# Order of the first weights, values and masked rows in the preparation of a graph attention kernel

### Which function is being tuned?

```python
lQ = masked_x @ Wlq;  lK = x @ Wlk;  lV = x @ Wlv + blv        # x, masked_x: 4096 x 256
gQ = masked_x @ Wgq;  gK = x_bar @ Wgk;  gV = x_bar @ Wgv + bgv  # x_bar: mean of the rows of x
es = masked_x @ Wes;  eV = masked_x @ Wev + bev
local_scores = where(adj, lQ @ lK.T * scale, -1e9)              # 4096 x 4096
# softmax over [local_scores, gQ @ gK.T * scale, es], weights lV, gV, eV
res = le / denom @ lV + ge / denom * gV + ee / denom * eV
x_recon = maximum(res, masked_x)
out = layernorm(x + x_recon)
```

### What was edited?

The query and key weights are loaded ahead of the value weight. TensorE transposes both of them and multiplies them before it does any values; the two halves of the values of block 0 then stand on either side of the transposition of block 1. VectorE splits the value weight after it has copied the transposed query weight. ScalarE and VectorE split block 1 of x ahead of the value sums of block 0. At the end of the preparation VectorE turns and splits the masked rows ahead of the value sums of the last block. Two unused buffers move the addresses of some others.

```diff
+        sb("apart1", [P, 80], F32, prep)
         raw = {k: sb(f"raw_{k}", [P, C, D], F32, prep) for k in ("wlq", "wlk", "wlv")}
...
+        sb("apart2", [P, 96], F32, prep)
         wv_hi = sb("wv_hi", [P, C, D], F32R, prep)
...
             load_x(0, 0, 0)
-            sp.dma_start(raw["wlv"][:], rows_by_chunk(wlv)).then_inc(wv_loaded, 16)
             sp.dma_start(raw["wlq"][:], rows_by_chunk(wlq)).then_inc(wlq_loaded, 16)
             sp.dma_start(raw["wlk"][:], rows_by_chunk(wlk)).then_inc(wlk_loaded, 16)
+            sp.dma_start(raw["wlv"][:], rows_by_chunk(wlv)).then_inc(wv_loaded, 16)
             load_x(1, 1, 0)
...
             x_transpose(0, 0, 0)
-            pe.wait_ge(warmed, 1)
-            pe.wait_ge(prep_dve, DVE_WV)
-            values(0, 0, range(0, SUB // 2))
             pe.wait_ge(wlq_loaded, 16)
             transpose_weight(raw["wlq"], M_BANK).then_inc(prep_pe, 1)
             pe.wait_ge(wlk_loaded, 16)
             transpose_weight(raw["wlk"], M_BANK + 1).then_inc(prep_pe, 1)
-            values(0, 0, range(SUB // 2, SUB))
             pe.wait_ge(prep_dve, DVE_WT)
             pe.wait_ge(wk_copied, 1)
             for r in range(C):
...
                 last.then_inc(prep_pe, 1)
+            pe.wait_ge(warmed, 1)
+            pe.wait_ge(prep_dve, DVE_WV)
+            values(0, 0, range(0, SUB // 2))
             x_transpose(1, 1, 0)
+            values(0, 0, range(SUB // 2, SUB))
             pe.wait_ge(prep_dve, DVE_A)
             keys(0, 0)
...
                            ACT.Copy).then_inc(wk_copied, 1)
+            x_hi(1, 1)
             v_hi(0, 0)
-            x_hi(1, 1)
             k_hi(0, 0)
...
-            dve.wait_ge(wv_loaded, 16)
-            step(dve.tensor_copy(wv_hi[:], raw["wlv"][:]))
-            step(dve.tensor_tensor(wv_lo[:], raw["wlv"][:], wv_hi[:].bitcast(F32), ALU.subtract))
-            at(DVE_WV)
...
             step(dve.tensor_copy(wq_t[:], ps[:, M_BANK, :].rearrange(two, c=C)))
             at(DVE_WT)
+            dve.wait_ge(wv_loaded, 16)
+            step(dve.tensor_copy(wv_hi[:], raw["wlv"][:]))
+            step(dve.tensor_tensor(wv_lo[:], raw["wlv"][:], wv_hi[:].bitcast(F32), ALU.subtract))
+            at(DVE_WV)
...
             dve.wait_ge(b_loaded, 16)
+            x_lo(1, 1)
             v_add(0)
-            x_lo(1, 1)
             v_lo(0)
...
             at(DVE_MEAN)
-            v_add(BLOCKS - 1)
             turn_masked_x(0)
             split_masked_x(0, 0)
             split_masked_x(0, 1)
+            v_add(BLOCKS - 1)
             v_lo(BLOCKS - 1)
             k_lo(BLOCKS - 1)
...
-DVE_WV = 2
-DVE_WT = 3
+DVE_WT = 1
+DVE_WV = 3
```

### Where does the old version spend its time?

How to read it: one execution, slowest core, us unless ns; L and a number is a source line. 1 busy time by engine, 2 the same in 40 slices (tenths; PEclk the granted TensorE clock), 3 DMA queues, 4 the chain that set the end, 5 groups by cost and what they waited for, 6 DMA issues and landing times.

```text
span 809.6 us, 16990 instructions
## 1 busy us (share of the span) xinstructions
PE 797.9 (99%) x5214; PEld 721.2 (89%) x5214; DVE 646.7 (80%) x1382; ACT 339.0 (42%) x594; POOL 252.5 (31%) x295
## 2 busy tenths in 40 slices
PE   8999999999999999999999999999999999999997
PEld 7898899999999999999999999999999999999986
DVE  3778778888887878888887878888887878888876
ACT  2451533444444433444444433444444434444442
POOL 0003223333323333333323333332323333333321
PEclk9999999999999999999999999999999999999999
DMA  7212588687878898787888888787888888787863
GB/s 221 85 52 53 176 242 247 213 232 225 231 225 219 237 249 241 221 234 215 227 228 219 239 245 239 225 231 212 230 232 215 243 244 238 225 227 223 248 168 90
DMA packets 153685, 171.37 MB, mean 212 GB/s; under 512 B 46912, under 2 KB 129472, under 8 KB 153664
## 3 DMA queue, kind: packets, MB, share of 16 engines
q1 hardware_dynamic: 153664, 171.11, 75.1%
HBM read 101.32 MB, written 69.73 MB: 211 GB/s over the span
## 4 chain that ended last, share of the span: by engine, by line
PE 95%; DVE 3%; issue 1%; ACT 1%; POOL 0%; POOLq 0%; DVEq 0%; ACTq 0%
PE ps L502 31%; PE ps L503 31%; PE ps L504 31%; PE ps L524 1%; DVE turned L934 1%; DVE v_sum L820 0%; PE ps L516 0%; DVE score L903 0%; PE ps L618 0%; ACT val L692 0%; PE ps L591 0%; ACT score L727 0%; DVE pt_lo L941 0%; ACT xs_hi L687 0%; PE ps L510 0%
## 5 line engine op out<-in xcount | busy, mean ns | idle before, releaser
L442 POOL TENSOR_SCALAR score<-adj_in 128x1024 f32<-128x1024 uint8 x128 | 135.5, 1058 | 510.2 <-DVE pt_lo L941 407.2
L738 ACT ACTIVATE pt_hi<-score 128x512 fp32r<-128x512 f32 x250 | 157.7, 631 | 321.2 <-PE ps L504 313.4
L502 PE MATMUL ps<-val,pt_hi 128*128 128x256 f32 x1024 | 285.5, 279 | 1.2 <-DVE pt_lo L941 0.9
L503 PE MATMUL ps<-val,pt_hi 128*128 128x256 f32 x1024 | 282.9, 276 | 0.0
L504 PE MATMUL ps<-val,pt_lo 128*128 128x256 f32 x1024 | 282.8, 276 | 0.0
L903 DVE CUSTOM_DVE_ANT_0 score<-ps,score 128x512 f32<-128x512 f32 x256 | 173.8, 680 | 86.0 <-PE ps L504 83.2
L502 PEld LDWEIGHTS ps<-val,pt_hi 128*128 128x128 f32 x1024 | 192.3, 188 | 13.6 <-DVE pt_lo L941 3.2
L503 PEld LDWEIGHTS ps<-val,pt_hi 128*128 128x128 f32 x1024 | 192.4, 188 | 11.4
L504 PE MATMUL ps<-kt_hi,mt_lo 128*128 128x512 f32 x512 | 202.4, 395 | 0.0
L503 PE MATMUL ps<-kt_lo,mt_hi 128*128 128x512 f32 x512 | 202.4, 395 | 0.0
L502 PE MATMUL ps<-kt_hi,mt_hi 128*128 128x512 f32 x512 | 201.7, 394 | 0.2 <-DVE mt_lo L784 0.2
(11 more groups left out here) (98 smaller groups left out, 582.3 us busy)
## 6 DMA issues: line engine op xcount, KB each, us to landing
spare<-turned SPq DMA_DIRECT2D x125, 512.0 KB, 4.2
score<-spare SPq DMA_DIRECT2D x500, 128.0 KB, 3.8
adj_in<-in_adj_dram SPq DMA_DIRECT2D x64, 256.0 KB, 3.5
x_in<-in_x_dram SPq DMA_DIRECT2D x8, 512.0 KB, 3.8
m_in<-in_L_gnn_masked_x_dram SPq DMA_DIRECT2D x64, 64.0 KB, 2.9
fin_in<-in_L_gnn_masked_x_dram SPq DMA_DIRECT2D x32, 128.0 KB, 2.3
fin_in<-in_x_dram SPq DMA_DIRECT2D x32, 128.0 KB, 4.6
out_dram<-y SPq DMA_DIRECT2D x32, 128.0 KB, 3.1
```

What stands on the lines that cost most here:

```text
L442: gp.tensor_scalar(score[par][:, cols], adj_in[:, cols], -1.0, MASKED, ALU.add, ALU.mult).then_inc(bias_ready, 1)
L502: pe.matmul(o, w_hi, m_hi, start=start, stop=False, skip_group_check=True)
L503: pe.matmul(o, w_hi, m_lo, start=False, stop=False, skip_group_check=True)
L738: act.activation(by_squares(pt_hi[g % 2][:]), transposed(i, par, g, by_tensor_engine(i, par, g)), ACT.Copy).then_inc(pt_hi_ready, 1)
```

### How fast was the old version?

| | before |
|---|---|
| median of 3 runs | 810.85 us (810.45 to 811.66) |
| profiled execution | 811.36 us, span 809.6 us |
| TensorE (PE) busy | 797.9 us, 99% |
| VectorE (DVE) busy | 646.7 us, 80% |
| ScalarE (ACT) busy | 339.0 us, 42% |
| GpSimd (POOL) busy | 252.5 us, 31% |
| PE busy in 0 to 10 us, 10 to 20 us | 6.21 us, 9.76 us |
| granted TensorE clock in 0 to 10 us, 10 to 20 us, after | 0.96, 0.87, 1.00 of 2.4 GHz |

### What did the forecast say?

TensorE, busy 99%, bounds the kernel. The beginning gains 1.3 us with the slow stretch or 3.0 us without; the end adds a 1.3 us stall: 0 to 1.7 us gained, so 810.0 us, range 808.2 to 811.6.

### Did it help?

The kernel needs nearly the same time, 0.29% less.

The kernel after takes 808.71 us (median of 9 executions, 807.87 to 812.25); the kernel before, run beside it, takes 811.48 us (9 executions). The medians lie 2.8 us apart. The recorded ratio, which is not the quotient of the two medians, is 0.9971 with a 95% interval of 0.9961 to 0.9982: 0.29% faster.

The account below looks back on a forecast made before the run.

Parts of the forecast that it names:

- the first gap: At the beginning, TensorE idles 2.27 us for the low part of block 0; about 1.75 us were to stay idle.
- Idle time at the beginning: TensorE's waits for the low parts of blocks 0 and 1, 2.27 and 0.86 us; idle time to fall about 1.6 us.
- The slow clock: Some 3.4 us at half clock behind the 2.27 us wait, worth about 1.7 us; returns in a little over half the cases.
- The end of the preparation: Masked rows delay the last value sum and last low part of the keys; mean products and first bias stall 1.3 us.
- the strongest way to the other side: Half clock returns on the weight product, and the late bias delays the first tile's masks and exponentials: 812.6 us; slower 0.08.
- better case: Beginning without the half-clock stretch gains 3.0 us; with the stall before the mean products, 1.7 us gained in sum.

### Why was the prediction right in most steps and too small in its sum?

The forecast was 810.0 us with a range of 808.2 to 811.6 us, and most of the chance on a change within 0.2%. The time was 808.71 us, inside the range, and the change, 0.29%, beyond what was called likeliest (faster by over 0.2% had a chance of 0.28). That the time fell inside the range owes something to luck: counted from the 810.85 us that the prediction started from, the range allowed a gain of 2.65 us at most, and the medians side by side are 2.8 us apart.

- **Main cause.** The beginning of the preparation got shorter: the values of block 1 start at 18.14 instead of 21.65 us. Half of this is idle time of TensorE (3.37 to 1.61 us), and nearly all of the other half is a stretch at half clock that follows the first gap. Together with 0.6 us from the moved addresses behind that point, and 1.3 us lost at the end of the preparation, this makes the 2.9 us between the two traces. With the new order and without the two unused buffers the kernel took 809.41 against 811.42 us. With 20 useless transpositions put into that gap of the kernel before, and nothing else changed, the granted clock in 10 to 15 us rose from 0.74 to 1.00 and the values of block 1 started 1.68 us earlier.
- **Idle time at the beginning.** The prediction had the weight transpositions go into the first gap, the product of the weights wait for the copied query weight with 1.75 us left idle, and the gap of 0.86 us ahead of block 1 close. Measured: 0.53 us for the key weight's load and 1.08 us for the copy, together 1.61 us, and no wait ahead of block 1. The wait for the load is one that the prediction did not have. It cost nothing extra here, as in an execution where the load came in time the wait for the copy alone was 1.62 us, but in one where it came late the two waits were 2.0 and 0.8 us. With block 1 split late again, a wait of 1.25 us came back and the kernel took 810.17 us.
- **The slow clock: its chance mis-sized.** The price of the one slow stretch of the kernel before, 1.7 us, was right (1.68 us with the gap filled). That it comes back in a little over half the cases was not: eight of nine executions had a mean granted clock of 0.998 or more. Over all four kernels that begin with the new order and no filling, the mean clock was 0.997 or less in 8 of 35 executions, and these took 1.7 to 4.1 us more than the median of the others of their kernel (812.25 us in the ninth one here), most of them clearly more than the 1.7 us forecast. An average clock does not tell where it fell, so for these the place of the slow stretch is inferred. Why less idle time mostly keeps the clock is open: it stayed at 1.00 with the idle time in two pieces and, in one execution, in a single piece of 1.62 us. The Trainium skill, "TensorE: Matmul & The Clock Gate", section "What's actually happening", says that the throttled state is the default and that activity releases it. The filled gap agrees on the part of activity, with 1.00 for 0.74; that the throttled state is the default no run here shows, as every trace has 1.00 in its first 5 us.
- **The end of the preparation: right in its wait, a little small.** The prediction had the masked rows push the last value sum back, and the last low part of the keys with it, so that the mean products wait 1.3 us. They wait 1.61 us, and 0.24 us ahead of the first scores vanish; between the keys of block 7 and the mean products the kernel after loses 1.27 us. With this part alone put back the wait was gone, and at a clock of 0.998 or more the kernel took 1.2 us less (807.53 against 808.70 us, medians of three and of eight executions); over all executions it took 808.51 against 808.71 us, as three of its six had a lower clock. That this cost grows through the first tile, the strongest way to the other side, did not happen: from the mean products to the end both take 740.7 us.
- **The step that was missing.** The prediction gave the two unused buffers no term, and no reason for that. They are worth 0.1 us for each block: 24 value passes take 2.82 instead of 2.95 us, 12 key passes 2.79 instead of 2.76 us. Over blocks 1 to 7 the traces show 0.61 us, and 0.00 us with the same order and without the buffers; with the buffers alone the kernel took 810.70 instead of 811.42 us.
- **The sum and the baseline.** The prediction found 1.6 us less idle time and 1.7 us of slow clock, 3.3 us, but entered 3.0 us (and 1.3 instead of 1.6 us with the slow clock back), with no reason given; measured are 3.51 us. It also left the 0.24 us saved ahead of the first scores out of its sum. Its better case was therefore 1.7 us, where its own terms give 3.3 - 1.3 + 0.24 = 2.2 us; the addresses add 0.6 to 0.7 us to that, which comes to about the measured gain of 2.8 us. It counted from 810.85 us, the median of three executions; nine gave 811.48 us.

Part stays open. When the gaps of the new beginning were filled with useless transpositions and the end was put back, the clock held in every execution but the kernel took 808.60 us, not the 807.3 us expected: TensorE waited 0.9 us near 790 us for a piece that goes out to memory and back. The kernel before with its gap filled lost 0.77 us in the same place. With the end put back and no filling the kernel arrived there as early, and in its profiled execution TensorE did not wait; so the earlier arrival alone does not bring the wait. Why the trip through memory took 0.8 to 1.0 us longer in the two kernels with filling is open. Open is also the price of the slow stretch in the total: executions of the kernel before in which the mean clock held at 0.999 were not faster but slower than the others (812.48 to 813.00 us), while with the two unused buffers alone added the two executions at 0.999 were 1.1 us faster than the other eight (809.43 and 809.71 us).

### What carries over to other kernels?

A gap on TensorE may cost twice: once for itself, and once for the half clock behind it, so price a gap by the granted clock of the stretch behind it as well as by the wait. Where two engines' work lists are reordered, follow every semaphore that the delayed item also releases: here the masked rows saved 0.24 us in one place and cost 1.61 us in another, since the last low part of the keys held up two engines. A change of buffer addresses is a term of its own; test it alone, since it needs no change of order to change the time of a matmul.

### What did the runs show of the hardware that was not expected?

- The address of the operands changes the pace of TensorE at full clock. With `raw`, `wk_t` and `a` moved by 320 bytes and `wv` and the buffers behind it by 704 bytes in each partition, 24 value passes of 256 columns went from 2.95 to 2.82 us, and 12 key passes of 512 columns from 2.76 to 2.79 us. Both directions were run, with and without the new order. The Trainium skill, "SBUF — State Buffer", section "Who interferes with whom", says that PE and ACT never wait on anyone. No row of these traces can confirm or contradict that. Whether the difference comes from other engines' accesses or from TensorE's own operands, no run here shows; the pace did change with nothing but the addresses moved.
- The load of the key weight landed at different times: in five profiled executions with the same order of loads TensorE could start on it at 7.36, 7.92, 7.97 and 8.02 us after a wait, and at 6.96 us without one. The waits, 0.53, 0.9, 1.3 and 2.0 us, spread further than the landings, since TensorE was done with the query weight sooner where they are longest.
- More idle time in two pieces did not always bring the slow clock: with waits of 2.0 and 0.8 us and a 0.66 us group between them the clock stayed at 1.00 in the profiled execution (three of the six executions of that kernel had a mean clock of 0.996 or less), while one wait of 2.27 us was followed by 0.74.
- Five of 27 executions of the kernel before, and two of 13 later ones, had a mean clock of 0.999 and still took 812.48 to 813.00 us, more than those at 0.997. No trace of one is at hand, so the reason is open.
